# A two-sample decoder on eight cores: softmax sums moved from ScalarE and GpSimd to a second matmul with ones

## The chip, the cores and the metric

The kernel runs on the 8 cores of one Trainium2 chip. Each core has the same program and its own two samples (16 samples in all); nothing is exchanged between cores. The metric is the device time in microseconds of the slowest core.

The engines are called as in the profile: PE (TensorE, matmuls, its weight loads PEld), DVE (VectorE), ACT (ScalarE), POOL (GpSimd) and SP (SyncE, which here only issues DMAs).

## The reference

A sample is 128 tokens of 256 features. Everything is float32.

```python
x = x + self_attention(layernorm(x))              # 16 heads of 16, causal
x = x + cross_attention(layernorm(x), ctx)        # 16 heads of 16, biases b_q b_k b_v b_o, no mask
y = layernorm(x)
for l in range(2):                                # a local transformer; 128 tokens are one window
    h = shift_token(y)                            # second half of the features from the token before
    q, k, v = split(h @ wqkv[l])                  # 8 heads of 64
    q, k = rotary(l2norm(q) * qs, l2norm(k) * ks)
    o = softmax(causal(8 * q @ k.T)) @ v
    y = y + o @ wo[l]
    h = layernorm(shift_token(y)) * ln_g + ln_b
    a, g = split(h @ w1[l] + b1[l])               # 682 hidden features each
    y = y + (a * gelu(g)) @ w2[l] + b2[l]         # exact gelu
x = x + y
```

All softmaxes are over 128 keys, so one head's probabilities are one 128x128 tile.

## The kernel before

A core computes both of its samples, interleaved by hand. Tokens are on the partitions for rows (`X`, `Y`), features for the transposed tiles. Each sample has four PSUM banks: `S[0]` and `S[1]` (called scores in the profile), `T` (transposes) and `O` (outputs).

There are four attention phases for each sample: `SELF` and `CROSS` with four quads (a quad is four heads, one bank of scores), called the wide phases here, and `LOCAL0` and `LOCAL1` with two quads. A quad goes through these steps:

- `scores` on PE, on top of the causal mask, which a bfloat16 matmul of `ident_16` and `mask_16` puts into the bank first (L357); cross scores have none;
- `maximum` on DVE (L576), in the local phases multiplied by the query norms (L586);
- `exponentials` on ACT: four activations of 128x128 with `accum_out`, which also give each row's sum (L745);
- `row sums` on DVE: the reciprocal of the four sums (L592);
- `normalise probabilities` on POOL: the quad times these reciprocals, 128x512 (L812);
- `transposes` on PE, four 128x128 (L402), and `read transposes`, the copy to `pT`, on DVE in the wide phases (L598) and on ACT in the local ones (L753);
- `attend` on PE: values times `pT`, products of 32 columns in the wide phases (16 heads of 16, two heads to a product, L412), of 64 columns in the local ones (L422).

Then come `read outputs` (ACT, L760; in the cross phase DVE, which adds `b_v`, L606), `output projection` on PE (L436) and `add` on DVE (L616). In a local phase the `shift` matmul, the statistics (L526), `deviations` on POOL (variance to the power -1/2, L807), the normalised rows (L547), their transposes (L474) and the MLP's first layer (L488), gates (L791), products (L681) and second layer (L496) follow.

In local phases bank `S[0]` holds the even heads and `S[1]` the odd ones, since the two halves of a 128-partition tile of queries feed them; a quad is thus every other head, and the attend waits for both quads.

The order of the work on every engine is written out in one table, `ORDER`: a list of "sample: step numbers". `both_samples` reads it, and `follow` lets each engine issue those of its own steps in this order. An engine executes them strictly in order, and semaphores tie the engines together. So a step that waits holds up all that stands behind it on its engine.

The DMA issues are outside the table: SP sends X of both samples, then identity, biases, context, mask and all weights in the order of use (L256 on); ACT's queue sends `w_self` (L699) and then loads the table of the exponential. PE starts with 12 matmuls on zeroes, 24 passes in the profile (L503).

## Time and profile before

| | us |
|---|---|
| median of 3 runs | 172.78 (172.78 to 173.35) |
| profiled execution, its own time | 170.18 |
| its span on the slowest core, number 4 | 168.5 |
| spans of the eight cores | 165.0 to 168.5 |
| busy: PE / DVE / ACT / POOL | 141.4 / 87.4 / 73.3 / 66.0 |
| DMA, whole program | 12.39 MB |

The profile shows one execution. Its own time is 1.7 us more than its span, and 2.6 us less than the median of the three timed runs. Times in the views are microseconds from the start of the span. A float32 matmul is recorded as two passes, so "x8" on PE are four matmuls. In a group of instructions by line the last three parts are the busy time, the mean in ns, and the idle time of the engine ahead of them with what ended it. On a timeline a bracket gives the idle time before a piece and who ended it. Weights are loaded until about 50 us; behind that the DMA queues are idle but for the results.

| stretch of the span, us | what the core does |
|---|---|
| 0 to 15 | loads, first layer norm, self projections |
| 15 to 40 | self attention |
| 40 to 62 | cross attention |
| 62 to 96 | local layer 0, attention |
| 96 to 116 | its MLP, and the projections of layer 1 |
| 116 to 148 | local layer 1, attention |
| 148 to 168 | its MLP |

### The profile page before, as it was taken

The page shows a single profiled execution, that of the slowest core. Times are in us where ns is not written, and L with a number is a line of the kernel's source. Part 1 is how long each engine was busy: PE and PEld are TensorE (multiplying, and loading weights), DVE is VectorE, ACT ScalarE, POOL GpSimd, SP SyncE. Part 2 cuts the span into 40 slices and gives each one's busy share as a digit, 9 for nine tenths or more (in the row PEclk, how much of TensorE's full clock was granted, in tenths as well). Part 3 has the DMA queues.
Part 4 walks back from the last instruction along what each step waited for, and adds up shares of the span by engine and source line. Part 5 has one row for each costly group of instructions (what it writes and reads, how often), then busy time and mean ns, then how long its engine had stood idle before and what let it go on. Part 6 is the DMA issues. An engine that isn't in the chain of part 4 may idle for free.

```text
span 168.5 us, 3188 instructions; the slowest of 8 cores (165.0 to 168.5 us)
## 1 busy us (share of the span) xinstructions
PE 141.4 (84%) x924; PEld 105.7 (63%) x924; DVE 87.4 (52%) x216; ACT 73.3 (43%) x275; POOL 66.0 (39%) x95
## 2 busy tenths in 40 slices
PE   6979689997898998767785999999965958599993
PEld 5866558885767753434464887776433647498971
DVE  1031759726887729996413263195397402326321
ACT  3022799221996022318962061342318883134410
POOL 5120249923468213996523020048071635231000
PEclk9999999999999999999999699999998799969999
DMA  5898399999820000000000000000000000000001
GB/s 74 239 263 154 80 290 346 300 338 350 334 76 6 0 2 0 0 4 0 0 0 0 4 0 0 0 6 0 2 0 0 0 0 4 0 0 0 6 25 37
DMA packets 6448, 12.39 MB, mean 73 GB/s; under 512 B 1740, under 2 KB 5024, under 8 KB 5920
## 3 DMA queue, kind: packets, MB, share of 16 engines
q1 hardware_dynamic: 5888, 11.40, 21.9%
q10 hardware_dynamic: 544, 0.79, 2.2%
q8 instruction: 8, 0.13, 0.3%
q14 instruction: 8, 0.07, 0.1%
HBM read 11.92 MB, written 0.26 MB: 72 GB/s over the span
## 4 chain that ended last, share of the span: by engine, by line
PE 41%; DVE 15%; ACT 14%; issue 12%; POOL 10%; DMA 4%; DVEq 1%; SPq 0%; POOLq 0%; ACTq 0%
ACT probs L745 11%; PE scores L488 8%; PE outputs L496 7%; PE transposes L436 6%; POOL probs L812 4%; DVE negmax L576 4%; DMA X<-in_x 4%; PE scores L322 3%; PE transposes L488 2%; PE scores L380 2%; POOL rstd L807 2%; DVE pT L638 2%; PE scores L436 2%; PE scores L412 2%; DVE ra L636 2%
## 5 line engine op out<-in xcount | busy, mean ns | idle before, releaser
L812 POOL TENSOR_TENSOR probs<-probs,rec 128x512 f32<-128x512 f32 x24 | 24.9, 1041 | 26.1 <-DVE rec L592 26.1
L488 PE MATMUL scores<-hT,w 128*128 128x128 f32 x128 | 17.5, 286 | 0.7 <-DVE hid L681 0.7
L488 PEld LDWEIGHTS scores<-hT,w 128*128 128x128 f32 x128 | 16.5, 201 | 2.1 <-issue 1.8
L322 PE MATMUL scores<-w_qkv,xL 128*128 128x512 f32 x32 | 14.8, 599 | 0.9 <-ACT xL L716 0.9
L745 ACT ACTIVATE probs<-scores,negmax,rn 128x128 f32<-128x128 f32 x32 | 14.2, 460 | 1.0 <-DVE negmax L586 0.8
L745 ACT ACTIVATE probs<-scores,negmax 128x128 f32<-128x128 f32 x32 | 11.5, 416 | 6.2 <-DVE negmax L576 6.1
L854 POOL TENSOR_TENSOR rn<-ss,minus_half 128x8 f32<-128x8 f32 x8 | 13.4, 1671 | 1.2
L576 DVE TENSOR_REDUCE negmax<-scores 128x4 f32<-128x512 f32 x16 | 10.8, 688 | 4.7 <-PE outputs L380 3.2
L852 POOL TENSOR_SCALAR ss<-ss 128x8 f32<-128x8 f32 x8 | 3.6, 448 | 22.2 <-DVE ss L622 22.2
L496 PE MATMUL outputs<-w,hid 128*128 128x256 f32 (+1 forms) x48 | 11.8, 387 | 0.0
L436 PE MATMUL transposes<-wo_loc,oT 128*128 128x256 f32 x32 | 10.1, 472 | 1.1 <-ACT oT L760 1.1
L592 DVE RECIPROCAL rec<-rsum 128x4 f32<-128x4 f32 x24 | 4.2, 174 | 13.0 <-ACT probs L745 12.6
L402 PE MATMUL scores<-ident,probs 128*128 128x128 f32 x64 | 9.7, 279 | 1.1 <-POOL probs L812 1.0
L791 ACT ACTIVATE gate<-scores,b 128x128 f32<-128x128 f32 x16 | 5.7, 367 | 10.3 <-PE scores L488 8.6
L322 PEld LDWEIGHTS scores<-w_qkv,xL 128*128 128x128 f32 x32 | 5.8, 190 | 6.6 <-issue 6.6
L402 PEld LDWEIGHTS scores<-ident,probs 128*128 128x128 f32 x64 | 7.1, 141 | 4.4 <-issue 4.2
L496 PEld LDWEIGHTS outputs<-w,hid 128*128 128x128 f32 (+1 forms) x48 | 8.5, 189 | 2.2 <-issue 1.3
L766 ACT ACTIVATE probs<-scores 128x512 f32<-128x512 f32 x8 | 4.8, 600 | 11.4 <-PE scores L322 11.4
L503 PE MATMUL transposes<-warm 128*128 128x256 f32 x24 | 8.0, 508 | 1.6 <-DVE warm L689 1.6
L436 PEld LDWEIGHTS transposes<-wo_loc,oT 128*128 128x128 f32 x32 | 7.2, 237 | 2.7 <-issue 1.6
L681 DVE SCALAR_TENSOR_TENSOR hid<-scores,b,gate 128x128 f32<-128x128 f32 x16 | 5.3, 348 | 6.2 <-ACT gate L791 6.2
L322 PE MATMUL outputs<-w_qkv,xL 128*128 128x512 f32 x16 | 8.2, 639 | 0.0
(137 smaller groups left out, 312.9 us busy)
## 6 DMA issues: line engine op xcount, KB each, us to landing
w_qkv<-in_w_qkv SPq DMA_DIRECT2D x2, 1536.0 KB, 16.5
w<-in_w SPq DMA_DIRECT2D x2, 1386.0 KB, 20.2
w<-in_w SPq DMA_DIRECT2D x2, 640.0 KB
wo_loc<-in_wo_loc SPq DMA_DIRECT2D x2, 512.0 KB, 17.5
w_cross<-in_w_cross SPq DMA_DIRECT2D x1, 768.0 KB, 10.1
w_self<-in_w_self ACTq DMA_DIRECT2D x1, 512.0 KB, 6.8
X<-in_x SPq DMA_DIRECT2D x2, 128.0 KB, 4.4
w_self<-in_w_self ACTq DMA_DIRECT2D x1, 256.0 KB, 7.1
```

Of the source, the lines that this page charges most:

```text
L322: last = pe.matmul(bank[:, at:at + width], xT[:, k, :], w[:, k, lo:lo + width], start=k == 0, stop=k == KT - 1)
L402: last = pe.transpose(m.banks[j][:, h * P:(h + 1) * P], m.probs[j][:, h, :], ident[:])
L436: last = pe.matmul(bank[:, 0:D], m.oT[:, t, :], w[:, t, :], start=t == 0, stop=t == tiles - 1)
L488: last = pe.matmul(bank[0:n, at:at + P], w_1[l][:, k, col:col + n], m.hT[:, k, :], start=k == 0, stop=k == KT - 1)
L496: last = pe.matmul(m.O[:, 0:D], m.hid[f][0:nf, :], w_2[l][0:nf, f, :], start=f == 0, stop=f == FT - 1)
L503: pe.matmul(samples[0].T[:, 0:2 * P], warm[:, 0:P], warm[:], start=True, stop=True)
L576: dve.tensor_reduce(m.negmax[j][:], m.banks[j][:].rearrange("p (h c) -> p h c", h=QUAD), AX.X, ALU.max, negate=True).then_inc(m.s_negmax_r ...
L681: dve.scalar_tensor_tensor(m.hid[f][0:nf, :], bank[0:nf, 0:P], b_1[0:nf, l, 0, f:f + 1], m.gate[f % 2][0:nf, :], ALU.add, ALU.mult).then_i ...
L745: last = act.activation(m.probs[j][:, h, :], m.banks[j][:, h * P:(h + 1) * P], ACT.Exp, scale=scale, bias=m.negmax[j][:, h:h + 1], accum_o ...
L791: act.activation(m.gate[f % 2][0:nf, :], bank[rows, at:at + P], ACT.Gelu, bias=b_1[rows, l, 1, f:f + 1]).then_inc(m.s_gate_ready, 1)
L812: pool.tensor_tensor(m.probs[j][:], m.probs[j][:], m.rec[j][:].unsqueeze(2).broadcast_to([P, QUAD, P]), ALU.mult).then_inc(m.s_normed, 1)
L854: pool.tensor_tensor(rn, ss, minus_half[:, 0:HEADS], ALU.pow).then_inc(m.s_rn_ready, 1)
```

## The change

**Sums by matmul.** The exponentials have no `accum_out`; the steps `row sums` and `normalise probabilities` are gone. The transposes take the raw exponentials. `attend` does everything twice: once with columns of ones (`ones_pair` in the wide phases, `ones` in the local ones) in place of the values, which gives each head's sum on the very partitions where its output stands, and once with the values. DVE then takes the reciprocal of the sums, 128x256 (`reciprocals`, L642 of the new program), into a buffer of `probs`, and multiplies with it as it reads the output (`read outputs`, L654). In a wide phase that is one pair of 128x256 for a sample, in a local phase two.

**Wide attends by two quads.** `attend_pairs` takes two quads in a call, and successive products go to different groups of 32 PSUM partitions, `(g + 2 * t) % 4`. The second tile of an attention's output has its halves swapped thereby, so the second tile of `wo_self` and `wo_cross` is loaded with its halves swapped.

**Local heads by tile.** Local scores go to banks `T` and `O`, ahead of which a new step, `local masks`, puts the masks. `local_exponentials` reads from both banks, so that quad 0 of `probs` holds heads 0 to 3 and quad 1 heads 4 to 7. Transposes, attend, reciprocals, `read outputs` and the output projection (`project_out_local`) then go by halves: heads 0 to 3 can be projected before heads 4 to 7 are there. The sum goes to bank `O`.

**Bias folded.** `b_v` isn't added to the cross output. Once, `fold_bias` multiplies it by `wo_cross` on PE, `read_fold` adds `b_o`, and the result `b_all` takes the place of `b_o`. Cross scores wait for it.

**Constants made on chip.** POOL makes identity, mask and shift matrix by `affine_select`; their three DMAs are gone. `w_self` is issued by SP behind both X, the small `own` and `b_cols` by ACT.

**Tables ahead.** `gelu ahead` and `exp ahead` are activations of one column that load the table of the next function early.

**New order.** `ORDER` is written anew. Both samples' statistics stand ahead of both normalisations as before, with the deviations of both between them; local values are projected before the scores.

The diff, cut:

```diff
-    0: statistics 0, deviations 0; 1: statistics 0; 0: normalise 0; 1: deviations 0; 0: transpose rows 0; 1:
...
+    0: statistics 0, deviations 0; 1: statistics 0, deviations 0; 0: normalise 0; 1: normalise 0; 0: masks,
...
+        m["rec"] = [t[:].rearrange("p h c -> p (h c)")[:, 0:D] for t in m.probs[0:2]]
...
-            sp.dma_start(ident[:], a["c_ident"]).then_inc(ld_ident, 16)
-            sp.dma_start(b_cols[:], a["b_cols"]).then_inc(ld_biases, 16)
+            sp.dma_start(w_self[:, :, 0:2 * D], a["w_self"][:, :, 0:2 * D]).then_inc(ld_self, 16)
+            sp.dma_start(w_self[:, :, 2 * D:], a["w_self"][:, :, 2 * D:]).then_inc(ld_self_v, 16)
...
-            sp.dma_start(mask[:], a["c_mask"]).then_inc(ld_mask, 16)
...
+            for w, src, loaded in ((wo_self, a["wo_self"], ld_self_out), (wo_cross, a["wo_cross"], ld_cross_out)):
+                sp.dma_start(w[:, 0, :], src[:, 0, :]).then_inc(loaded, 16)
+                sp.dma_start(w[0:P // 2, 1, :], src[P // 2:P, 1, :]).then_inc(loaded, 16)
+                sp.dma_start(w[P // 2:P, 1, :], src[0:P // 2, 1, :]).then_inc(loaded, 16)
...
-            sp.dma_start(shift[:], a["c_shift"]).then_inc(ld_small, 16)
...
+            def local_masks(m, phase):
+
+                pe.wait_ge(ident_16_set, 1)
+                pe.wait_ge(mask_set, 1)
+                pe.wait_ge(m.s_xT_ready, 2 + 2 * (phase - CROSS))
+                pe.wait_ge(m.s_v_ready, 1 + phase)
+                for bank in (m.T, m.O):
+                    add_mask(bank)
...
-                        last = pe.matmul(m.S[j][:, t * P:(t + 1) * P], m.qTl[rows, t, :], m.kTl[rows, t, :],
+                        last = pe.matmul((m.T, m.O)[j][:, t * P:(t + 1) * P], m.qTl[rows, t, :], m.kTl[rows, t, :],
...
             def transpose_probs(m, phase, j):
-                pe.wait_ge(m.s_normed, BEFORE[phase] + j + 1)
+                pe.wait_ge(m.s_probs_ready, BEFORE[phase] + j + 1)
...
             def attend_pairs(phase, m, j):
...
+                pe.wait_ge(m.s_pT_ready, BEFORE[phase] + 2 * j + 2)
+                values = m.V if phase == SELF else m.Vc
+                for bank, stationary, done in ((m.S[1], lambda e, at: ones_pair[:, e, :], m.s_sum_bank),
+                                               (m.S[0], lambda e, at: values[:, e, at:at + PAIR], m.s_av_bank)):
+                    for e in range(2):
+                        for g in (2 * j, 2 * j + 1):
+                            for t in range(KT):
+                                row = (g + 2 * t) % QUAD * GROUP
+                                last = pe.matmul(bank[row:row + PAIR, t * P:(t + 1) * P], stationary(e, t * P + g * PAIR),
+                                                 m.pT[g][:, 2 * t + e, :], start=e == 0, stop=e == 1)
+                    last.then_inc(done, 1)
+
+            def attend_local(phase, m, j):
...
+                if j == 1:
+                    pe.wait_ge(m.s_probs_ready, BEFORE[phase] + 2)
+                for bank, at, stationary, done in (((m.S[0], m.T)[j], (D, 0)[j], lambda h: ones[:, 0:DH], m.s_sum_bank),
+                                                   (m.S[j], 0, lambda h: m.Vl[:, h * DH:(h + 1) * DH], m.s_av_bank)):
+                    for i in range(QUAD):
+                        half, t = i % 2, i // 2
+                        last = pe.matmul(bank[half * DH:(half + 1) * DH, at + t * P:at + (t + 1) * P],
+                                         stationary(QUAD * j + i), m.pT[j][:, i, :], start=True, stop=True)
+                    last.then_inc(done, 1)
...
+            def project_out_local(m, phase, j):
...
+                if j == 0:
+                    pe.wait_ge(m.s_probs_ready, BEFORE[phase] + 2)
+                for t in (2 * j, 2 * j + 1):
+                    last = pe.matmul(m.O[:, 0:D], m.oT[:, t, :], wo_loc[phase - LOCAL0][:, t, :], start=t == 0, stop=t == IT - 1)
+                if j == 1:
+                    last.then_inc(m.s_proj_bank, 1)
+
+            def fold_bias(m):
...
+                for t in range(KT):
+                    column = (b_cols[:, 2, 0:1], b_turned[:, 1:2])[t]
+                    last = pe.matmul(m.T[:, 0:D], column.broadcast_to([P, P]), wo_cross[:, t, :], start=t == 0, stop=t == KT - 1)
+                last.then_inc(fold_bank, 1)
...
-                dve.reciprocal(m.rec[j][:], m.rsum[j][:]).then_inc(m.s_rec_ready, 1)
+            def reciprocals(m, phase, j=0):
+
+                if phase <= CROSS:
+                    dve.wait_ge(m.s_sum_bank, 2 * phase + 2)
+                    dve.reciprocal(m.rec[0], m.S[1][:, 0:D]).then_inc(m.s_rec_ready, 1)
+                    return
...
+                sums = (m.S[0][:, D:2 * D], m.T[:, 0:D])[j]
+                dve.reciprocal(m.rec[j], sums).then_inc(m.s_rec_ready, 1)
...
+            def read_outputs(m, phase, j=0):
+
+                dve.wait_ge(m.s_rec_ready, OT_AFTER[phase] + j)
+                dve.wait_ge(m.s_av_bank, 2 * phase + (2 if phase <= CROSS else j + 1))
+                dve.tensor_tensor(m.oT[:].rearrange("p t c -> p (t c)")[:, j * D:(j + 1) * D], m.S[j][:, 0:D], m.rec[j],
+                                  ALU.mult).then_inc(m.s_oT_ready, 1)
+
+            def read_fold(m):
...
+                dve.tensor_tensor(b_all[:], m.T[:, 0:D], b_o[:], ALU.add).then_inc(folded, 1)
...
-            act.dma_start(w_self[:, :, 0:2 * D], a["w_self"][:, :, 0:2 * D]).then_inc(ld_self, 16)
-            act.dma_start(w_self[:, :, 2 * D:], a["w_self"][:, :, 2 * D:]).then_inc(ld_self_v, 16)
+            act.dma_start(own[:], a["c_own"]).then_inc(ld_own, 16)
+            act.dma_start(b_cols[:], a["b_cols"]).then_inc(ld_biases, 16)
...
+            def gelu_ahead(m, l):
+                act.activation(table[:, 1 + l:2 + l], warm[:, 0:1], ACT.Gelu)
+
+            def exp_ahead(m, l):
+                act.activation(table[:, 1 + DEPTH + l:2 + DEPTH + l], warm[:, 0:1], ACT.Exp)
...
-                                          bias=m.negmax[j][:, h:h + 1], accum_out=m.rsum[j][:, h:h + 1])
...
+            def local_exponentials(phase, m, j):
+                for half in range(2):
+                    act.wait_ge(m.s_max_scaled, BEFORE[phase] - BEFORE[LOCAL0] + half + 1)
+                    for t in (2 * j, 2 * j + 1):
+                        h = 2 * t + half
+                        last = act.activation(m.probs[j][:, h - QUAD * j, :], (m.T, m.O)[half][:, t * P:(t + 1) * P], ACT.Exp,
+                                              scale=m.rn[:, 0, h:h + 1], bias=m.negmax[half][:, t:t + 1])
+                return last
...
-            def normalise_probs(m, phase, j):
-                i = BEFORE[phase] + j
-                pool.wait_ge(m.s_rec_ready, i + 1)
-                pool.tensor_tensor(m.probs[j][:], m.probs[j][:],
-                                   m.rec[j][:].unsqueeze(2).broadcast_to([P, QUAD, P]), ALU.mult).then_inc(m.s_normed, 1)
...
+            pool.affine_select(ident[:], ones[:], [[-1, P]], ALU.is_equal, 0.0, base=0, channel_multiplier=1).then_inc(ident_set, 1)
+            pool.affine_select(mask_16[:], zeros[:], [[-1, P]], ALU.is_ge, MASKED, base=0, channel_multiplier=1).then_inc(mask_set, 1)
...
-OT_AFTER = (1, 1 + KT, 2 + KT, 3 + KT)
-AV_AFTER = (4, 8, 9, 10)
+OT_AFTER = (1, 2, 3, 5)
```

PE around the output projections of local layer 0, before. The underscored number is the sample, or the quad for probs and pT; scores_0 and scores_1 are the two banks S; an "x4" counts matmuls here.

```order
L402 MATMUL scores_0<-ident,probs_0 128x128 x8
L422 MATMUL outputs<-pT_0,Vl 64x128 x8
L402 MATMUL scores_1<-ident,probs_1 128x128 x4
L436 MATMUL transposes<-wo_loc,oT 128x256 x4
L402 MATMUL scores_1<-ident,probs_1 128x128 x4
L469 MATMUL outputs<-Y,shift 128x128
L422 MATMUL outputs<-pT_1,Vl 64x128 x8
L474 MATMUL transposes<-ident,xn 128x128 x2
L436 MATMUL transposes<-wo_loc,oT 128x256 x4
L488 MATMUL scores_0<-hT,w 128x128 x4
```

Sample 0's output projection and its shift stand between parts of sample 1's transposes, and all of sample 1's projection stands behind sample 0's transposed rows, right ahead of sample 0's first MLP layer (the last row). After:

```order
L464 MATMUL outputs<-wo_loc,oT 128x256 x4
L415 MATMUL scores_1<-ident,probs_1 128x128 x8
L509 MATMUL outputs<-Y,shift 128x128
L443 MATMUL scores_1<-pT_1,ones 64x128 x4
L443 MATMUL scores_1<-pT_1,Vl 64x128 x4
L443 MATMUL transposes<-pT_1,ones 64x128 x4
L443 MATMUL scores_1<-pT_1,Vl 64x128 x4
L464 MATMUL outputs<-wo_loc,oT 128x256 x2
L514 MATMUL transposes<-ident,xn 128x128 x2
L464 MATMUL outputs<-wo_loc,oT 128x256 x2
L528 MATMUL scores_0<-hT,w 128x128 x4
```

Sample 0's projection stands in one piece, its two halves side by side, ahead of sample 1's transposes. Sample 1's attends, ones first, follow the shift; half of its projection stands ahead of sample 0's transposed rows and half behind them.

DVE at the same place, before: from the last reciprocals of sums, past sample 0's sum into Y and its statistics, to its normalised rows.

```order
L592 RECIPROCAL rec_0<-rsum_0 128x4
L576 TENSOR_REDUCE negmax_1<-scores_1 128x4
L586 TENSOR_TENSOR negmax_1<-negmax_1,rn 128x4
L592 RECIPROCAL rec_1<-rsum_1 128x4 x2
L616 TENSOR_TENSOR Y<-transposes,Y 128x256
L526 BN_STATS bn<-Y 128x6
L526 BN_STATS bn<-outputs 128x6
L528 BN_AGGR mv<-bn 128x2
L547 TENSOR_SCALAR xn<-Y,mv,rstd 128x128
L547 TENSOR_SCALAR xn<-outputs,mv,rstd 128x128
```

Between the statistics and the normalised rows nothing of the other sample stands. After, from sample 0's second reciprocal:

```order
L642 RECIPROCAL probs_0<-transposes 128x256
L654 TENSOR_TENSOR oT<-scores_0,probs_0 128x256
L669 TENSOR_TENSOR Y<-outputs,Y 128x256
L567 BN_STATS bn<-Y 128x6
L567 BN_STATS bn<-outputs 128x6
L569 BN_AGGR mv<-bn 128x2
L642 RECIPROCAL probs_1<-scores_1 128x256
L654 TENSOR_TENSOR oT<-scores_1,probs_1 128x256
L642 RECIPROCAL probs_1<-transposes 128x256
L587 TENSOR_SCALAR xn<-Y,mv,rstd 128x128
L587 TENSOR_SCALAR xn<-outputs,mv,rstd 128x128
L654 TENSOR_TENSOR oT<-scores_1,probs_1 128x256
```

The wide reciprocals and products are new, two pairs of each for a sample. Two reciprocals and one product of sample 1 (into probs_1 and its oT) stand between sample 0's statistics and its normalised rows.

## Rows read from the trace of the kernel before

**Rows 1.** The page's busy times by engine, and its slices of the granted clock.

```profile
PE 141.4 (84%) x924; PEld 105.7 (63%) x924; DVE 87.4 (52%) x216; ACT 73.3 (43%) x275; POOL 66.0 (39%) x95
...
PEclk9999999999999999999999699999998799969999
```

**Rows 2.** The table by stage: stretch, length, busy us of each engine, clock, DMA.

```profile
20.00:30.00 10.00, 8.51 (x78) 6.59 (x79) 7.28 (x18) 10.00 (x57) 7.80 (x13) 1.00 0.86 281
...
15.00:40.00 25.00, 22.19 (x196) 17.57 (x200) 15.11 (x35) 13.94 (x73) 12.69 (x24) 1.00 0.86 271
...
86.00:95.80 9.80, 7.70 (x42) 6.21 (x43) 2.52 (x8) 1.95 (x4) 2.34 (x4) 0.83 0.01 2
```

**Rows 3.** The chain of waits in local layer 0: start us, us, what.

```profile
85.95 1.98 PE transposes L436 x8
...
88.02 0.43 DVE Y L616
...
92.62 3.20 PE transposes L436 x8
...
95.83 0.91 PE scores L488 x8
```

**Rows 4.** The timeline of local layer 1: start us, us, line, operation, tiles.

```profile
127.59 1.28 ACT L745 ACT_TABLE_LOAD   x1
...
128.88 0.46 ACT L745 ACTIVATE probs<-scores,negmax,rn 128x128 f32<-128x128 f32 x1
...
141.30 0.42 DVE L616 TENSOR_TENSOR Y<-transposes,Y 128x256 f32<-128x256 f32 x1 [2.41 <-PE transposes L436]
...
145.68 2.75 PE L436 MATMUL transposes<-wo_loc,oT 128*128 128x256 f32 x8
```

**Rows 5.** Groups of instructions by line and shape, POOL, DVE and ACT.

```profile
L812 POOL TENSOR_TENSOR probs<-probs,rec 128x512 f32<-128x512 f32 x24 | 24.9, 1041 | 26.1 <-DVE rec L592 26.1
...
L592 DVE RECIPROCAL rec<-rsum 128x4 f32<-128x4 f32 x24 | 4.2, 174 | 13.0 <-ACT probs L745 12.6
...
L536 DVE TENSOR_TENSOR own_pair<-own 128x2 f32<-128x2 f32 x1 | 0.2, 153 | 0.0
...
L616 DVE TENSOR_TENSOR Y<-transposes,Y 128x256 f32<-128x256 f32 x4 | 1.7, 424 | 9.2 <-PE transposes L436 9.2
...
L753 ACT COPY pT<-scores 128x512 f32<-128x512 f32 x8 | 4.7, 597 | 4.0 <-PE scores L402 4.0
...
L791 ACT ACTIVATE gate<-scores,b 128x128 f32<-128x128 f32 x16 | 5.7, 367 | 10.3 <-PE scores L488 8.6
```

**Rows 6.** The timeline of ACT: two exponentials, and a pair of gates.

```profile
77.01 0.46 ACT L745 ACTIVATE probs<-scores,negmax,rn 128x128 f32<-128x128 f32 x1
...
77.46 0.45 ACT L745 ACTIVATE probs<-scores,negmax,rn 128x128 f32<-128x128 f32 x1
...
98.09 0.63 ACT L791 ACTIVATE gate<-scores,b 128x128 f32<-128x128 f32 x2
```

**Rows 7.** The timeline of PE: cross attends, first local projection, local attend.

```profile
55.59 2.85 PE L412 MATMUL scores<-pT,Vc 128*32 128x128 f32 x32
...
60.25 3.60 PE L322 MATMUL scores<-w_qkv,xL 128*128 128x512 f32 x8
...
83.70 1.09 PE L422 MATMUL outputs<-pT,Vl 128*64 128x128 f32 x16 [0.82 <-ACT pT L753]
```

**Rows 8.** The timeline of the start: DMA issues, PE and DVE.

```profile
1.06 0.64 ACTq L699 DMA_DIRECT2D w_self<-in_w_self  x1
...
1.50 0.42 SPq L257 DMA_DIRECT2D X<-in_x  x1
...
1.61 7.95 PE L503 MATMUL transposes<-warm 128*128 128x256 f32 x24 [1.61 <-DVE warm L689]
...
8.09 0.43 DVE L526 BATCH_NORM_STATS2 bn<-X 128x6 f32<-128x256 f32 x1 [3.82 <-DMA X<-in_x]
...
10.69 0.41 PE L308 MATMUL transposes<-ident,xn 128*128 128x128 f32 x2 [0.91 <-DVE xn L547]
```

## What was predicted

> **What bounds the kernel now.** I read the page's busy times and slices first. PE is busy for 141.4 of 168.5 us, more than any other engine, and its clock is at full speed but for a few slices [rows 1]. So PE looks like the bound, and the question is where it isn't. The table by stage answers: from 20 to 30 us ACT is busy for all of 10.00 us with the exponentials, and from 86 to 95.8 us PE has 7.70 busy us out of 9.80 at a mean granted clock of 0.83, while DVE, ACT and POOL are nearly idle [rows 2]. That second stretch is latency: one sample's attention tail, step after step, with nobody else to fill PE.
>
> The chain of waits shows the tail of local layer 0. Sample 0's exponentials start at 77.01 [rows 6], its output projection at 85.95, the sum into Y at 88.02; then sample 1's output projection takes 3.20 us for 8 matmuls that took sample 0 1.98, since the clock there is partly at the lower of its levels, 1.2 instead of 2.4 GHz, and the first MLP layer of sample 0 begins at 95.83 [rows 3]. In layer 1 it is the same with a table load ahead: load at 127.59, exponentials from 128.88, Y at 141.30, sample 1's projection from 145.68 [rows 4]. What is gained there is kept, because from the first MLP layer on PE has work of both samples without a gap.
>
> **The change, part by part.** The sum is made on the profiled execution: span 168.5 us, its own time 170.18; the median of the three runs is 172.78, so I carry 2.6 us over at the end.
>
> *Start.* Both first statistics stand ahead of both normalisations on DVE, so sample 0 waits for sample 1's X. X of sample 1 is issued at 1.50, with w_self already sent by ACT's queue, and DVE gets it at 8.09 [rows 8]. Now w_self is issued behind both X on one queue, so X should land some us earlier. But PE is in its 24 warm matmuls until 1.61 + 7.95 = 9.56 [rows 8], and they stay. What goes is the gap before sample 1's transposes: 0.91 of idle time and their start at 10.69 instead of about 9.7, 1.0 us. POOL makes identity and mask by three 128x128 selections, an operation this trace has not; at no more than the 1.04 us of a 128x512 product, which is four times as large, each [rows 5], they end before 7 us, and POOL is wanted only to have rstd before 9.4: nothing. A selection of over 2 us would cost 1 to 3 us here. The load with swapped halves and the folded bias (4 matmul passes and one DVE sum, once) fall where PE waits for the second layer norm: nothing; 1 us if that cover is gone. **-1.0.**
>
> *Exponentials without sums.* The accumulating activation starts every 0.45 us (77.01, 77.46); two gates of the same size take 0.63 together and one alone 0.37, so the second follows after 0.26, and the wide phases have one in about 0.35 (28 pairs of records in the 10 us of rows 2). I take 0.09 us off each: 0.36 per quad, 2.9 us for the eight quads of a wide phase, 0.7 for the eight exponentials of a local sample [rows 2, 6].
>
> *POOL's normalisation.* 24 products of 1.04 us and 24 reciprocals of 0.17 go [rows 5]; each quad loses 1.4 us of latency with its semaphores. In the wide phases other quads cover it; in the local ones it is on the chain.
>
> *What comes instead on DVE.* 12 reciprocals of 128x256 and 12 products of 128x256. The product is priced by the sum into Y, same size, 0.42 [rows 5]. The reciprocal at this size is the unknown. Below: as fast as that sum, 0.42. Above: a 128x4 reciprocal takes 174 ns and a 128x2 sum 153; if the 21 ns belong to four elements, 5.3 ns each, 256 take 1.4 and with the fixed part 1.5 us; if they belong to the two that it has more, 10.5 each, 2.8 us [rows 5]. I take 0.45, by the nearest size; both ends stay in the range. On DVE as a whole 12 x 0.87 come and 24 x 0.17 and the casts and bias products go, about +5 us on an engine that idles for 81 [rows 1].
>
> *The attends.* Passes of a 32- or 64-column product: 192 before, 384 after (half of them with ones). A full-width pass takes 0.91 / 8 = 0.114 [rows 3]. The 32 quad-by-quad passes at 55.59 take 2.85, 0.089 each; the 16 of a local attend, which alternate between two column halves, 1.09, or 0.068 [rows 7]: halves run side by side. Now four successive products go to four different column groups. Between 0.028 (four side by side) and 0.114 (one after the other) I take 0.03: 32 passes cost 1.0, two of them 2.0 against 2.85. In the local phase two groups at 0.068 give 2.2 for 32 passes, half of it while ACT still makes the other half: +1.1 on PE, 0.5 of it on the chain.
> The page "TensorE: Matmul & The Clock Gate" of the Trainium skill (Part 3: Packing small matmuls) says weight loads overlap running matmuls only across row groups, which would rule this out; by it the passes would be serial, the third rival below. The 0.068 speaks against it.
>
> *Wide phases together.* PE reaches sample 0's first local projection (60.25 before [rows 7]) after sample 1's attends, its oT and its projection; the attends save 0.9, the ACT queue 1.45 per sample and phase, three of which lie ahead of that point, of which DVE, next in line with 15 of 25 us busy [rows 2] and in-order, gives back most. Bounds 0 and 0.9 + 4.3 = 5.2. **-1.5.**
>
> *Local layer 0.* Before: 77.01 to 88.02, 11.0 us. After, for sample 0, whose steps now stand together: 8 exponentials x 0.36 = 2.9; two copies of transposed probabilities 2 x 0.6 = 1.2 [rows 5]; second attend 1.1; reciprocal and product 0.45 + 0.42 + 0.3 for three hand-overs; half a projection (4 passes at 1.98 / 8) 1.0: 7.3. Gain 3.7. Then sample 1's projection: it stood after sample 0's transposes and ran 3.20 at the lower clock; half of it is now ahead, and sample 1 itself is earlier. Of the 3.2, hT of sample 0 covers about 1; I take 1.5. On the other side sample 1's reciprocal, product and second reciprocal are queued on DVE ahead of sample 0's normalise (the order shown with the change): 1.3 against 1.0 us of waiting for rstd, cost 0.5. **-4.7.**
>
> *Local layer 1.* Before: 128.88 to 141.30, 12.4, and 1.28 of table load ahead of it, which a one-column exponential now fetches earlier [rows 4]. After: 7.3 again. 5.1 + 1.3, 1.0 from sample 1's projection, minus 0.5. The early Gelu load takes 1.28 from in front of the gates, behind which PE has three tiles of work: 0.3. **-7.2.**
>
> Sum -14.4: the profiled execution goes to 155.8, the median to 158.4.
>
> ```text
> 170.2 - 1.0 - 1.5 - 4.7 - 7.2 = 155.8;  + 2.6 = 158.4
> ```
>
> **The rivals.**
> *The reciprocals become the bound.* For: DVE is in order, four of them stand ahead of a step of the other sample, and 174 ns for four elements is no cheap operation [rows 5]. Against: a fixed part of 150 to 165 ns explains all of the 174. At 1.5 us, 1.05 more each: on the path one in the self phase, two in the cross phase, three in each local layer (sample 0's second, sample 1's two ahead of the normalise), nine, less 2 us of rstd waiting: 9 x 1.05 - 2 = +7.5, 166. It takes over from about 0.8 us on; at 2.8 us it is 9 x 2.35 - 2 = +19, 177, slower.
> The page "VectorE: DVE Perf Modes" (Walkthrough: the 8-slice pipeline in each mode) says the reciprocal uses an iterative divide with a repeat count of 8. If that means eight cycles an element, 256 elements are near 2.3 us (an estimate from that page), and the same nine would give +15, 173. No row of this trace is large enough to tell.
> *The local gains are taken back by the other sample.* PE follows a written order in which sample 0's MLP stands behind sample 1's second half projection; if sample 1's chain (its exponentials start only after sample 0's copies) ends last, half of the 11.9 goes: 164. For: that is just what the 3.20 us of [rows 3] are. Against: ACT and DVE are nearly idle there, and sample 1's steps end about 1 us before PE wants them by the same sum.
> *Slower: the attends run one pass after the other.* If passes in one PSUM bank's four column groups don't overlap, 256 wide passes cost 0.114 instead of 0.03 and 128 local ones 0.114 instead of 0.068: 21.5 + 5.9 = 27 us more on PE, of which the ACT-bound stretches hide some 7: 178. It decides from 14 us of added PE time on, about 0.08 per wide pass. Against: 0.068 in [rows 7]. For: four groups at once were never seen, and 0.089 in the same rows is near serial.
>
> **How the numbers follow.** Forecast as worked out, 153 to 163: 0.50. Gains half taken back, 163 to 167: 0.17. Reciprocals the bound, 163 to 177: 0.24, a quarter of it within or above no change. Attends serial, or a start spoilt by POOL's selections on top of slow reciprocals: 0.09, slower. Faster by over 0.5% (what a measurement of this kernel can tell from no change): 0.50 + 0.17 + 0.18 = 0.85; within 0.04; slower 0.11. The range reaches from 152 (wide phases at their bound, 3.7 less, and 2.7 of the 3.5 us of sample 1's two projections that I left standing gone too) to 170, which leaves out the slow end of the reciprocals and the serial attends.
>
> **What would show it.** The 128x256 reciprocal's mean (right up to 0.5, the rival from 0.8). 32 wide passes in about 1.0 us. Exponentials of the wide phases 0.26 us apart, local ones 0.36. First exponential of a local layer to the sum into Y in 7 to 8 us, for sample 0. No table load in front of an exponential or gate on the chain. Sample 1's first transposes at 9.7. It is wrong if DVE leads the chain in 20 to 58 us, if PE waits for DVE ahead of the local output projections, or if the stretch between the Y sum and the MLP is as long as before.

## The result: slower by 3.4%

The changed kernel takes 176.56 us (median of 4 runs, 175.4 to 177.35) against 173.06 (172.78 to 173.41): a ratio of 1.034, 95% interval 1.028 to 1.040. I had forecast 158.4, with a range of 152 to 170. The profiled execution takes 175.4 us, its slowest span is 172.7.

Of its page, the busy times and the clock, which answer [rows 1]:

```profile
PE 144.2 (83%) x1120; PEld 106.8 (62%) x1120; DVE 106.9 (62%) x212; ACT 63.4 (37%) x178; POOL 41.6 (24%) x79
...
PEclk9999999999999879999957999999999987969998
```

ACT lost 10 us, POOL 24, as the change says. DVE gained 19.5 us, where I had 5. The groups by line and shape show with what; the first three rows are the 12 reciprocals, the last the 12 products, both of which I had priced from [rows 5]:

```profile
L642 DVE RECIPROCAL probs<-scores 128x256 f32<-128x256 f32 x4 | 7.0, 1758 | 1.4 <-PE scores L443 1.4
...
L635 DVE RECIPROCAL probs<-scores 128x256 f32<-128x256 f32 x4 | 7.0, 1751 | 0.0
...
L642 DVE RECIPROCAL probs<-transposes 128x256 f32<-128x256 f32 x4 | 7.0, 1748 | 0.0
...
L654 DVE TENSOR_TENSOR oT<-scores,probs 128x256 f32<-128x256 f32 x12 | 5.1, 422 | 1.2 <-DVE probs L642 1.0 <-DVE probs L635 0.2
```

The product costs the 0.42 that I took. The reciprocal costs 1.75 us, not 0.45. What that does in local layer 0 stands on DVE's timeline (start, us, line, operation, tiles, idle time before):

```profile
82.59 1.76 DVE L642 RECIPROCAL probs<-scores 128x256 f32<-128x256 f32 x1
84.52 0.42 DVE L654 TENSOR_TENSOR oT<-scores,probs 128x256 f32<-128x256 f32 x1 [0.17 <-DVE probs L642]
84.86 1.75 DVE L642 RECIPROCAL probs<-transposes 128x256 f32<-128x256 f32 x1
86.78 0.42 DVE L654 TENSOR_TENSOR oT<-scores,probs 128x256 f32<-128x256 f32 x1 [0.17 <-DVE probs L642]
...
93.51 1.76 DVE L642 RECIPROCAL probs<-scores 128x256 f32<-128x256 f32 x1 [1.06 <-PE scores L443]
95.44 0.42 DVE L654 TENSOR_TENSOR oT<-scores,probs 128x256 f32<-128x256 f32 x1 [0.17 <-DVE probs L642]
95.78 1.75 DVE L642 RECIPROCAL probs<-transposes 128x256 f32<-128x256 f32 x1
97.44 0.25 DVE L587 TENSOR_SCALAR xn<-Y,mv,rstd 128x128 f32<-128x128 f32 x1
```

The first four lines are sample 0: 4.6 us from the sums to the last product. The last four are sample 1's two reciprocals, and sample 0's normalised rows behind them. PE meanwhile waits for DVE, which I had named as a sign of being wrong. On core 0 (the bracket is the idle time before a piece):

```profile
84.17 1.10 PE L464 MATMUL outputs<-wo_loc,oT 128*128 128x256 f32 x4 [1.94 <-DVE oT L654]
86.33 1.10 PE L464 MATMUL outputs<-wo_loc,oT 128*128 128x256 f32 x4 [1.05 <-DVE oT L654]
...
92.49 1.10 PE L464 MATMUL outputs<-wo_loc,oT 128*128 128x256 f32 x4 [1.84 <-DVE oT L654]
94.54 0.66 PE L514 MATMUL transposes<-ident,xn 128*128 128x128 f32 x2 [0.94 <-DVE xn L587]
94.99 1.92 PE L464 MATMUL outputs<-wo_loc,oT 128*128 128x256 f32 x4
```

The last piece does the work of the first in 1.92 instead of 1.10 us: behind these waits PE's granted clock is partly at the lower of its two levels. The table by stage of the same core (stretch, length, busy us with counts of PE, weight loads, DVE, ACT and POOL, granted clock, DMA), from sample 0's local scores to its first MLP tile in both layers:

```profile
72.40:98.60 26.20, 18.26 (x140) 13.97 (x140) 17.46 (x29) 10.54 (x24) 5.71 (x8) 0.91 0.00 1
127.90:152.20 24.30, 17.88 (x140) 13.61 (x141) 16.01 (x28) 10.51 (x25) 4.89 (x7) 0.93 0.01 1
```

**How the runs are compared.** Chips and single cores differ by some us, so I read each trace on all eight cores and take medians: when the local scores of sample 0, its first MLP tile, and the last sum of the kernel end. The expectations call that last end the "median span"; the true spans are 2 to 3 us longer. The last two columns are the stages: from the end of sample 0's local scores to the end of its first MLP tile.

```text
us, medians of 8 cores   cross    local 0      1st MLP   local 1      1st MLP    last    stages
                         output   scores s0    tile      scores s0    tile       sum     local 0, local 1
before                    60.0      74.0        95.6      123.7       148.8      165.2   21.4   25.5
changed                   59.6      73.0        99.3      128.0       153.4      169.3   26.2   25.9
copies for all 12         58.6      71.6        91.1      119.4       137.8      153.6   19.6   18.5
copies, wide 4 alone      58.0      71.0        98.2      126.5       152.4      168.3   27.3   26.0
copies, local 8 alone     60.6      73.5        93.1      121.3       139.7      155.6   19.6   18.4
local cure                60.3      73.5        93.4      121.4       140.3      156.2   19.9   19.0
```

Some timed runs fell into a slower state of the chip, which comes with any kernel; timed values below are means of the runs that didn't, and ratios are to the kernel before, timed beside them (170.6 to 171.8 us).

A stage can be split at sample 0's sum into Y. Ahead of it lie sample 0's two reciprocals, behind it sample 1's two:

```text
us, medians of 8 cores      layer 0: first exp.   sum into Y     layer 1: first exp.   sum into Y
                            to sum into Y         to first MLP   to sum into Y         to first MLP
before                      11.0                  6.0            12.6                  7.3
changed                     12.6                  9.2            12.9                  9.5
changed, matmuls on zeroes  12.6                  9.4            12.0                  9.8
copies for all 12           10.0                  5.9             9.5                  6.4
local cure                  10.1                  6.2             9.9                  6.4
```

### The profile page after: what moved, and what is told of

Same layout as the page of the kernel before. It is cut to its first block, busy times and chain, and to the rows that moved or that the text cites. A ratio compares the mean times of both kernels' runs of the same rounds, so it can differ in the third digit from the quotient of the medians.

```text
span 172.7 us, 3495 instructions; the slowest of 8 cores (170.1 to 172.7 us)
## 1 busy us (share of the span) xinstructions
PE 144.2 (83%) x1120; PEld 106.8 (62%) x1120; DVE 106.9 (62%) x212; ACT 63.4 (37%) x178; POOL 41.6 (24%) x79
## 4 chain that ended last, share of the span: by engine, by line
PE 56%; DVE 26%; issue 10%; ACT 2%; POOL 2%; DVEq 1%; POOLq 0%; ACTq 0%
PE scores L528 8%; DVE probs L642 7%; PE outputs L536 6%; PE scores L326 6%; PE outputs L464 4%; PE transposes L543 4%; DVE negmax L618 4%; PE scores L415 4%; DVE pT L648 3%; PE transposes L528 3%; PE outputs L326 3%; PE scores L319 2%; PE scores L394 2%; PE transposes L407 2%; POOL rstd L875 1%
## 5 line engine op out<-in xcount | busy, mean ns | idle before, releaser
L464 PE MATMUL outputs<-wo_loc,oT 128*128 128x256 f32 x32 | 11.6, 498 | 8.7 <-DVE oT L654 8.7
L326 PE MATMUL scores<-w_qkv,xL 128*128 128x512 f32 x32 | 16.4, 656 | 0.2 <-ACT xL L782 0.2
L464 PEld LDWEIGHTS outputs<-wo_loc,oT 128*128 128x128 f32 x32 | 6.9, 239 | 11.6 <-issue 10.7
L808 ACT ACTIVATE probs<-scores,negmax 128x128 f32<-128x128 f32 x32 | 9.0, 373 | 9.7 <-DVE negmax L618 9.6
L891 POOL TENSOR_TENSOR YB<-Y,b 128x256 f32<-128x256 f32 x4 | 2.9, 726 | 34.5 <-DVE Y L669 34.5
L415 PEld LDWEIGHTS scores<-ident,probs 128*128 128x128 f32 x64 | 8.6, 162 | 2.5 <-issue 2.2
L873 POOL TENSOR_SCALAR vare<-mv 128x1 f32<-128x1 f32 x10 | 2.3, 226 | 30.6 <-DVE mv L569 30.6
L618 DVE TENSOR_REDUCE negmax<-scores 128x4 f32<-128x512 f32 x8 | 5.4, 687 | 6.4 <-PE outputs L394 6.3
L827 ACT COPY pT<-scores 128x512 f32<-128x512 f32 x8 | 4.8, 595 | 12.5 <-PE scores L415 12.4
L642 DVE RECIPROCAL probs<-scores 128x256 f32<-128x256 f32 x4 | 7.0, 1758 | 1.4 <-PE scores L443 1.4
```

Of the source, the lines that this page charges most:

```text
L326: last = pe.matmul(bank[:, at:at + width], xT[:, k, :], w[:, k, lo:lo + width], start=k == 0, stop=k == KT - 1)
L415: last = pe.transpose(m.banks[j][:, h * P:(h + 1) * P], m.probs[j][:, h, :], ident[:])
L464: last = pe.matmul(m.O[:, 0:D], m.oT[:, t, :], wo_loc[phase - LOCAL0][:, t, :], start=t == 0, stop=t == IT - 1)
L618: dve.tensor_reduce(m.negmax[j][:], bank[:].rearrange("p (h c) -> p h c", h=QUAD), AX.X, ALU.max, negate=True).then_inc(m.s_negmax_ready, 1)
L642: dve.reciprocal(m.rec[j], sums).then_inc(m.s_rec_ready, 1)
L808: last = act.activation(m.probs[j][:, h, :], m.banks[j][:, h * P:(h + 1) * P], ACT.Exp, bias=m.negmax[j][:, h:h + 1])
```

## Experiments

### Copies in place of the reciprocals: all, wide alone, local alone

```diff
-                    dve.reciprocal(m.rec[0], m.S[1][:, 0:D]).then_inc(m.s_rec_ready, 1)
+                    dve.tensor_copy(m.rec[0], m.S[1][:, 0:D]).then_inc(m.s_rec_ready, 1)
...
-                dve.reciprocal(m.rec[j], sums).then_inc(m.s_rec_ready, 1)
+                dve.tensor_copy(m.rec[j], sums).then_inc(m.s_rec_ready, 1)
```

> The changed kernel with each of its 12 wide reciprocals (128x256, 1.75 us each in its trace) replaced by a plain copy of the same size, so the outputs aren't divided by the sums; all else is as changed. A: the price of the reciprocals is the whole miss. Then my own sum holds (it had 0.45 for each): 158 to 161 us. B: it is the rival's nine on the path, 9 x (1.75 - 0.45) - 2 = 9.7 us, and the rest of the miss is in the new order and in lost TensorE clock: 166 to 168. C: the reciprocals are mostly hidden and the order is to blame: 172 or more.

> The changed kernel with only the four reciprocals of the self and cross phases replaced by copies (outputs of these phases not divided by their sums). Each frees 1.3 us of VectorE between 15 and 58 us, where it is busy for nearly all the time. A: all four are on the way to the first local projection, and the slow-clock stretch from 59.2 to 64.4 us (5.1 instead of 3.6 us) goes with them: 4 x 1.3 + 1.5 = 6.7 less, 170. B: only sample 0's self one and sample 1's cross one count: 2.6 less, 174.

> The changed kernel with only the eight reciprocals of the two local phases replaced by copies (outputs of these phases not divided by their sums). A: in each layer sample 0's two and, through the queue ahead of its normalised rows, sample 1's two count, 4 x 1.3 = 5.2 a layer, less 1 to 2 of waiting that is there anyway: 7 to 9 less in all, 168 to 170. B: only sample 0's second one a layer counts, since the first runs beside the exponentials: 2.6 less, 174.

These kernels leave out the division by the sums. Measured, last sum: 153.6, 168.3 and 155.6 us, against 169.3. (Timed: 162.0 from two runs, 173.0 and 160.5 from one each; the traces on eight cores are the better measure here.) The price of the 12 reciprocals is 15.7 us, all of the loss and more: with copies the kernel beats the one before by 11.5. In the first run, the copy in the reciprocal's place takes 0.42 us, about the 0.45 that I had forecast for it, so its 153.6 is the test of everything else in my sum, which wanted 165.2 - 14.4 = 150.8. The time lies just above theory A's 158 to 161 (the profiled execution took 162.17, and its true spans have a median of 155.8) and well below B's 166 to 168, the rival's nine on the path.

The local eight cost 13.7 us and the wide four 1.0 or 2.0, though DVE was busiest in the wide phases. Eight times 1.33 is 10.6; so local ones cost more than their time, and wide ones much less than 5.3. Theory A of the wide run, all four on the path, fell, and B had 2.6; of the 1.6 that are gained up to the cross outputs the first local stage gives 1.1 back. Theory A of the local run had the right steps and too small a price, 7 to 9. The stages say where: 6.6 and 7.4 us more in the two local ones. For core 4 with copies throughout:

```profile
71.60:91.20 19.60, 16.25 (x142) 12.46 (x141) 12.22 (x29) 10.56 (x24) 5.55 (x8) 1.00 0.00 1
119.40:138.00 18.60, 16.02 (x142) 12.54 (x141) 10.94 (x28) 10.67 (x25) 4.46 (x8) 1.00 0.01 2
```

PE's clock is 1.00 in both; it was 0.91 and 0.93 in the changed kernel. PE needs 16 busy us here and 18 there for the same matmuls.

### The price by size

```diff
-                    dve.reciprocal(m.rec[0], m.S[1][:, 0:D]).then_inc(m.s_rec_ready, 1)
+                    dve.reciprocal(m.rec[0][:, 0:P], m.S[1][:, 0:P])
+                    dve.reciprocal(m.rec[0][:, P:D], m.S[1][:, P:D]).then_inc(m.s_rec_ready, 1)
```

> The changed kernel with each reciprocal of a wide phase as two of 128x128; one look for the duration. If the price is by element, (1753 - 174) / 252 = 6.3 ns each from 128x4 and 128x256, a half takes 0.149 + 128 x 0.00627 = 0.95 us. If it goes by instruction, 1.7.

Groups by line of that run:

```profile
L635 DVE RECIPROCAL probs<-scores 128x128 f32<-128x128 f32 x4 | 3.8, 950 | 0.0
L636 DVE RECIPROCAL probs<-scores 128x128 f32<-128x128 f32 x4 | 3.6, 894 | 0.0
```

0.95 and 0.89 us: the price goes by element, 0.15 us and 6.3 ns for each element of a partition. The page "VectorE: DVE Perf Modes" of the Trainium skill (Walkthrough: the 8-slice pipeline in each mode) says that the reciprocal is an iterative divide with a repeat count of 8. A price by element agrees with that in kind; my estimate of 2.3 us from that count was too high by 0.55.

### Is the excess the clock? Matmuls on zeroes in PE's waits

```diff
+                for _ in range(4 if j == 0 else 3):
+                    pe.matmul((m.O, m.S[0])[j][:, 0:D], warm[:, 0:P], warm[:], start=True, stop=True)
                 pe.wait_ge(m.s_oT_ready, OT_AFTER[phase] + j)
```

> The changed kernel, reciprocals at full price, with 4 and 3 matmuls on zeroes ahead of the two halves of each local output projection, where TensorE waits 1.9 and 1.1 us for them; their results are overwritten. Local stages cost 6.8 us a layer more with reciprocals of 1.75 us than with copies, but four times 1.33 is only 5.3. A: the other 1.5 is TensorE's clock, which falls to a mean of 0.74 to 0.83 behind these waits. Then the granted clock stays near 1 and the median span falls from 169.5 to 166 or 167. B: the other 1.5 is queueing: the clock stays up and the time stays at 169 or more.

The same stages, core 0, with those matmuls:

```profile
73.00:99.00 26.00, 22.79 (x178) 17.79 (x175) 17.98 (x31) 10.56 (x24) 5.62 (x8) 1.00 0.01 1
127.00:152.00 25.00, 22.43 (x177) 18.15 (x175) 16.47 (x28) 10.99 (x26) 4.95 (x8) 1.00 0.01 1
```

The clock is back at 1.00, and the stages take 25.6 and 24.4 us (26.2 and 25.9 without). The last sum is at 167.7, 1.6 earlier; timed, 172.0 us, a ratio of 1.001 (0.994 to 1.008). So the clock is at least 0.6 and 1.5 us of the 6.6 and 7.4. The rest, 6.0 and 5.9, is four reciprocals a layer at 1.33, 5.3, and about 0.6 more. The split stage shows both pairs of reciprocals at a full clock: sample 0's cost 2.6 and 2.5 us ahead of the sum into Y (two at 1.33 are 2.7), sample 1's 3.5 and 3.4 behind it. So the excess lies behind the sum into Y; that piece is 0.2 and 0.3 longer with the added matmuls than without, and what else is in it stays open. Theory A had the clock's part of that 1.5 a layer right in layer 1 and too high in layer 0.

> The kernel before with 3 matmuls on zeroes ahead of each local output projection, written to the bank that the projection overwrites. Its own clock falls to 0.83 from 86 to 95.8 us. A: its 3.20 us projection goes back to 1.98 and the median span from 165 to 163 or 164. B: the waits are too long and sit elsewhere (the normalised rows), so the clock falls all the same: 165.

The same in the kernel before (3 matmuls ahead of each local projection) was no faster: a timed ratio of 1.009 (1.002 to 1.016), and the last sum at 168.5 instead of 165.2. Its clock stayed at 0.97 (median of the cores), and its first local stage grew from 21.4 to 23.7. So neither A nor quite B: the clock fell all the same, and the added matmuls cost time of their own. Where its decisive waits lie I haven't tested.

### Sample 0's rows ahead of sample 1's reciprocals

The order alone is changed: `normalise 3`, `transpose hidden 0`, `hidden rows 0`, `first layer 0 0` and `0 1` of sample 0 go ahead of sample 1's `reciprocals 2 0` or `local output projection 2 0`, and likewise in layer 1.

> The changed kernel with another order alone, reciprocals at full price: in both local layers sample 0's normalised rows, their transposes and its first two MLP tiles stand ahead of sample 1's reciprocals and projection. A: sample 1's two reciprocals in VectorE's queue (3.5 us of 1.75 each) are on sample 0's path: 2 to 2.5 us less a layer, median span 165 to 167 against 169.5. B: sample 1's chain then ends last by as much: no change.

Sample 1's chain ends last, as in B, and by more than it had: last sum at 171.0 (169.3), timed 177.9. Sample 0's first MLP tile comes at 96.5, 2.8 earlier, but sample 1's projection at 101.0 instead of 98.0, and the stretch from the first MLP tile to the next layer's scores takes 33.0 us instead of 28.3. DVE's timeline of core 4:

```profile
94.42 0.40 DVE L727 TENSOR_SCALAR hT<-transposes,ln_g,ln_b 128x128 f32<-128x128 f32 x1
94.74 1.75 DVE L642 RECIPROCAL probs<-scores 128x256 f32<-128x256 f32 x1
96.66 0.42 DVE L654 TENSOR_TENSOR oT<-scores,probs 128x256 f32<-128x256 f32 x1 [0.17 <-DVE probs L642]
97.00 1.75 DVE L642 RECIPROCAL probs<-transposes 128x256 f32<-128x256 f32 x1
98.92 0.42 DVE L654 TENSOR_TENSOR oT<-scores,probs 128x256 f32<-128x256 f32 x1 [0.17 <-DVE probs L642]
```

Both samples need the same engine for 3.5 us, and in these two orders whichever is put second ends last. Moving sample 0 ahead doesn't take the four reciprocals of a layer off the path.

### Tables alone, in the kernel before

> The kernel before with one part of the change: activations of one column that load the exponential's table ahead of layer 1 and the Gelu's ahead of each MLP. My sum had 1.3 for the first and 0.3 for the second of the Gelu loads: 1.3 to 1.9 us less. Rival: the load ahead of the exponentials lay beside VectorE's maxima, so nothing changes by more than 0.5.

The load is now at 122.04 on core 4, the exponentials follow their maxima at 125.61:

```profile
122.04 1.28 ACT L709 ACT_TABLE_LOAD   x1
...
125.61 0.46 ACT L752 ACTIVATE probs<-scores,negmax,rn 128x128 f32<-128x128 f32 x1
```

From sample 0's scores to its first exponential layer 1 now takes 2.7 us instead of 4.0, on every core: 1.3, the term that my sum had for it. The median of the whole stage falls from 25.5 to 23.5 us, but the cores of both kernels lie at either about 23.5 or about 25.5, and more of them at the lower value here, so I can't put that difference down to the tables. The last sum comes at 164.4 instead of 165.2; timed (170.2 against 170.8) the two can't be told apart.

### A cure: spread small reciprocals with the identity

The exponentials accumulate row sums again; DVE inverts 128x4; PE multiplies the inverse, each column repeated 64 times as weights, with the identity (in the wide phases GpSimd first widens it to 16 columns a head), which puts it on the partitions of the outputs in place of the sums.

```diff
+                dve.reciprocal(m.small[j][:], m.rsum[j][:]).then_inc(m.s_small_ready, 1)
...
-                                         stationary(QUAD * j + i), m.pT[j][:, i, :], start=True, stop=True)
+                                         m.Vl[:, h * DH:(h + 1) * DH] if values else m.small[j][:, i:i + 1].broadcast_to([P, DH]),
+                                         m.pT[j][:, i, :] if values else ident[:], start=True, stop=True)
...
-                dve.reciprocal(m.rec[j], sums).then_inc(m.s_rec_ready, 1)
+                dve.tensor_copy(m.rec[j], sums).then_inc(m.s_rec_ready, 1)
```

The first form, in all phases, had ScalarE do the copy:

> A cure that computes the reference: the exponentials accumulate their row sums again (0.09 us each more), VectorE takes reciprocals of 128x4 (0.17 us), and TensorE spreads them to the partitions of the outputs with the identity, in place of the products with ones; ScalarE copies the result (0.38 us), VectorE multiplies. VectorE loses 12 x 1.75 and gains 24 x 0.17 us. If A holds (price alone): 160 to 163, with the copy on the path of each half. If B: 168 to 170. If it is slower than that, ScalarE's copies hold up the other sample's exponentials.

168.3 us timed, a ratio of 0.986 (0.973 to 0.999) to the kernel before; last sum at 163.8, local stages 23.3 and 21.5. ScalarE's copies are late, as its timeline on core 0 shows:

```profile
84.86 0.37 ACT L848 COPY probs<-scores 128x256 f32<-128x256 f32 x1
85.11 0.48 ACT L837 ACTIVATE probs<-transposes,negmax,rn 128x128 f32<-128x128 f32 x1
...
86.86 0.40 ACT L848 COPY probs<-transposes 128x256 f32<-128x256 f32 x1
```

Sample 0's two copies stand behind two quads of sample 1's exponentials, and DVE waits 1.52 and 1.61 us for them. With the copy on DVE, and the cure in the local phases alone:

> A cure that computes the reference, with the wide phases as in the changed kernel. In the local phases the exponentials accumulate row sums, VectorE takes 128x4 reciprocals, TensorE spreads them with the identity in place of the products with ones, and VectorE, not ScalarE, copies them (0.42 us) before it multiplies. That is the kernel with copies for the local reciprocals plus 16 x 0.09 us of accumulating and the small reciprocals beside it. A (only the price of the eight local reciprocals counts): median span of the cores 156 to 159 us, against 165 before. B (accumulating and the spread rows cost as much as they save): 163 or more.

> The local cure timed once more, beside these and with more rounds, for its ratio to the kernel before. Its own trace gave 155.8 us of median span; I expect a ratio of 0.93 to 0.95. Lower clocks on single cores would hide part of it.

161.5 us, and in the second timing 161.0 against 171.8: a ratio of 0.937, interval 0.931 to 0.943. The last sum is at 156.2, as theory A had it (156 to 159). The groups of the first run that stand where eight 1.75 us reciprocals were:

```profile
L651 DVE RECIPROCAL small<-rsum 128x4 f32<-128x4 f32 x8 | 1.4, 172 | 0.5 <-ACT probs L828 0.5
...
L647 DVE COPY probs<-scores 128x256 f32<-128x256 f32 x4 | 1.7, 424 | 1.4 <-PE scores L447 1.4
L647 DVE COPY probs<-transposes 128x256 f32<-128x256 f32 x4 | 1.7, 414 | 0.0
```

> The cure in all four phases: in the wide ones the exponentials accumulate again, VectorE takes 128x4 reciprocals, GpSimd widens them to 16 columns a head, TensorE spreads them, and VectorE copies 128x256 instead of the 1.75 us reciprocals; outputs are those of the reference. The four wide reciprocals cost 2.0 us in all (153.5 against 155.5 with copies). A: the accumulation costs ScalarE 0.09 x 16 a sample and phase and gives this back: within 1 us of the local cure, 155 to 157 median span. B: VectorE bounds these phases, so it is 2 us less, 154.

In the wide phases it loses: ratio 0.948 (0.942 to 0.954), last sum at 158.6 against 156.2. The cross outputs come at 62.2 instead of 60.3. A's direction, and past its 1 us: accumulating, widening and spreading cost more there than four long reciprocals save; which of the three, no run parts. This run differs from the first form in the engine of the copies (and where they stand in the order), and the last sum moves from 163.8 to 158.6: 5.2 us for copies on the queue that is busy.

### Why local layer 0 gained less

> The local cure with one step moved in layer 0: sample 0's second maximum stands right behind its first, ahead of sample 1's sum of keys and sum of squares. With copies for reciprocals layer 0 gained 1.8 us of the 4.7 that my sum had, and sample 0 needed 10.0 us from its first exponential to its sum into Y where I had 7.3. A: the steps of the two samples interleave there, and the late maximum (1.1 us of ScalarE idle ahead of the third exponential) is a part: 0.5 to 1 us less in the stage from sample 0's scores to its first MLP tile (19.9 us in the cure). B: sample 1, delayed by 0.7, ends last: no change.

> The same, and in layer 0 sample 0's second transposes, first attend and first product stand ahead of sample 1's scores and maxima, and the copy of sample 1's queries behind sample 0's exponentials. A: sample 0 gets its 7.3 to 8 us and the stage falls from 19.9 to 18. B: sample 1's scores come 1 to 2 us later and its projection, not sample 0's rows, is last: 20 to 21, and the kernel no faster.

Both on the local cure. The first: stage 19.8 (19.9), sample 0's first exponential to its sum into Y 10.0 (10.1), last sum at 156.0: no change. Its timed ratio, 0.962 (0.950 to 0.973), is above the cure's, and its trace doesn't show why. The second: stage 21.3, last sum at 157.2, timed ratio 0.961 (0.945 to 0.977). The stage is a little above B's 20 to 21, but not for B's reason. From sample 0's first exponential to its sum into Y it takes 11.4 us instead of 10.1, and from there to the first MLP tile 6.3 instead of 6.2: sample 0's own steps got longer. Sample 1's scores end at 82.7 instead of 80.7, and DVE, here on core 7, takes their maxima ahead of sample 0's second copy:

```profile
83.37 0.69 DVE L623 TENSOR_REDUCE negmax<-transposes 128x4 f32<-128x512 f32 x1
...
84.34 0.69 DVE L623 TENSOR_REDUCE negmax<-outputs 128x4 f32<-128x512 f32 x1
...
85.24 0.42 DVE L647 COPY probs<-transposes 128x256 f32<-128x256 f32 x1
```

So neither run gave sample 0 its steps in one piece, and what that would be worth isn't measured.

## Why the prediction was wrong, step by step

- **The reciprocal, the step that failed.** I bounded it by 0.42 and 1.5 or 2.8 us and took 0.45 "by the nearest size"; it measured 1.75. The nearest size was that of another operation. The only row of a reciprocal, 174 ns for four elements against 153 for a sum of two, gave one bound of 5.3 ns an element, close to the measured slope of 6.3; the row alone couldn't tell it from 10.5 or from nothing. I took the value that a cheap operation has, and priced 12 of them at 5.4 us instead of 21.
- **How many count, the second step that failed.** The rival had nine on the path, less 2 us: 9.7 at the measured price, and 158.4 + 9.7 = 168.1 would still lie in my range. With copies the loss is 15.7. In the local layers the price of all eight shows, in two pairs a layer, and PE's clock falls behind the waits that they make, another 0.6 and 1.5 us at least. I had counted six there, less the waiting for rstd, and nothing for the clock. In the wide phases the four cost 1 to 2 us, not three times 1.3. The 6.0 us between 9.7 and 15.7, and 2.9 us of gains that fell short, are what takes the time past 170.
- **Start: 1.0 forecast, 0.8.** Sample 1's transposed rows are read at 9.8 instead of 10.9, and the first scores begin 0.8 us earlier, in the medians over cores (0.6 with copies). POOL's selections take 0.29 us each, well under the 1.04 that I allowed.
- **Exponentials: 0.26 apart in the wide phases, 0.36 in the local ones.** Right; local pairs start 0.70 apart (77.29 and 77.99 on core 0). In the wide phases a quad starts at 24.86 and the next at 25.88, 0.255 each:

```profile
24.86 1.14 ACT L808 ACTIVATE probs<-scores,negmax 128x128 f32<-128x128 f32 x4 [0.82 <-DVE negmax L618]
25.88 1.16 ACT L808 ACTIVATE probs<-transposes,negmax 128x128 f32<-128x128 f32 x4
```

- **Attends: 1.0 us for 32 wide passes.** Right: the chain of waits has them at 1.08, so four column groups do run side by side, 0.034 a pass, and the rival of serial passes is out. In the kernel before, passes of the same width to one column group start 0.109 apart (the last eight ahead of 58.4 us on core 4), so it is the change of group that does it. In the local phases 32 passes take 2.1 us, where I had 2.2.

```profile
23.12 1.08 PE scores L429 x32
24.32 1.08 PE scores L429 x32
```

The page "TensorE: Matmul & The Clock Gate" of the Trainium skill (Part 3: Packing small matmuls) lets weight loads overlap running matmuls only where their row groups differ, and I drew from it that these passes would be serial. The trace differs: these loads use all 128 rows, and one from 24.36 to 24.47 us on core 2 lies inside a matmul recorded from 24.33 to 24.62. The page's table in the same part has a speedup of 2.38 for three column tiles, and in kind the trace agrees with it.

- **Wide phases: 1.5 forecast.** To the cross outputs 1.4 with the start, where I had 2.5; a further 1.0 lies between them and the local scores, where the first value projection was moved, which I hadn't priced. That it is this move, no run shows.
- **Local layer 0: 4.7 forecast, 1.8 with copies (2.8 on core 4, from which I had worked it out).** Mis-sized, and the step is sample 0's chain from its first exponential to its sum into Y: 11.0 before, 7.3 forecast, 10.0 measured. I wrote that sample 0's steps stand together. They don't: DVE takes sample 1's two maxima ahead of sample 0's first copy, as core 4 with copies shows, and PE sample 1's scores ahead of sample 0's second transposes.

```profile
78.92 0.69 DVE L618 TENSOR_REDUCE negmax<-transposes 128x4 f32<-128x512 f32 x1 [1.38 <-PE outputs L407]
...
79.89 0.69 DVE L618 TENSOR_REDUCE negmax<-outputs 128x4 f32<-128x512 f32 x1
...
80.79 0.42 DVE L642 COPY probs<-scores 128x256 f32<-128x256 f32 x1
```

  From that sum to the first MLP tile it is 5.9 us, against 7.6 before on core 4, a gain of 1.7 where I had 1.0; in the median, with 6.0 before, it is 0.1. Of the 2.9 us short, 2.7 thus lie ahead of sample 0's sum into Y, and not where the second rival had them, at sample 1's end.
- **Local layer 1: 7.2 forecast, 6.9 with copies.** The sum came out, by luck in its parts. Sample 0's chain takes 9.5 us, where I had 7.3 again, a gain of 3.1 instead of 5.1. That was made good mainly between the scores and the first exponential, 2.5 us gained where I had the table load's 1.3 alone; behind the sum into Y it is 1.0, where I had 0.8.
- Sum with copies: 11.5 of 14.4. With the reciprocal at its forecast price the time would have been within the range: 162.0 us timed, with copies.

## What to carry to other kernels

Before work is moved from a small tensor to a wide one, price the operation per element, from a row of that same operation, even if the row is tiny; here a slope that looked like noise (1.5 us for 256) was nearer to the 1.75 measured than a neighbour of the right shape (0.42), and where two prices are so far apart one run of that operation alone settles it. A sum in matmul form is broadcast for free, but whatever follows it is then done on all the copies: invert while it is small, and broadcast the inverse. And a copy that a late step waits for belongs on the engine with nothing queued there, not on the one with the lower total: that was 5.2 us here.

## What the runs showed of the hardware

A DVE reciprocal costs 0.15 us and 6.3 ns for each element of a partition (128x4: 0.17, 128x128: 0.89 to 0.95, 128x256: 1.75 us), whereas a copy or a sum of 128x256 takes 0.42. Matmuls of 32 columns run at 0.034 us a pass to four different column groups in turn and at 0.109 to one, against 0.114 for full-width ones. PE's mean granted clock over a local stage was 1.00 with waits of 0.61 and 0.51 us ahead of its projections (core 4, copies) and 0.91 with waits of 1.94, 1.05, 1.84 and 0.94 us (core 0, changed kernel); with 7 matmuls on zeroes a sample in those waits it was 1.00 again. The 24 warm passes take 6.9 to 8.0 us on the cores of the kernel before and 6.8 to 8.2 on those of the changed one, so the spread is between cores and not from the change.
